# Attention of four batches as one sequence of 64 heads, with the dense work placed in slots between heads

**Profiler page.** One profiled execution on the slowest core, in us unless ns is written; L12 is line 12 of the kernel. 1 busy time (PEld: TensorE's weight loads), 2 busy tenths in 40 slices (PEclk: granted clock), 3 DMA queues, 4 the chain that ended last, 5 costly groups with the idle time before them and its releaser, 6 DMA issues.

```text
span 1485.5 us, 19925 instructions
## 1 busy us (share of the span) xinstructions
PE 1399.6 (94%) x6856; PEld 1129.8 (76%) x6856; DVE 869.6 (59%) x1938; ACT 537.3 (36%) x1185; POOL 182.4 (12%) x200
## 2 busy tenths in 40 slices
PE   7889989978998869999999999999999999999997
PEld 5667767866886647888888888888888888888885
DVE  5666486566657658754546554456454545544655
ACT  2773395277268325323122213112222212212321
POOL 2322131132213115510000000000000000000000
PEclk9989999989999979999999999999999999999999
DMA  7713550750473034400011100110200101110000
GB/s 262 188 34 115 189 138 28 223 170 18 127 233 80 0 115 124 117 29 29 15 57 35 65 0 1 43 56 2 70 30 1 36 8 57 65 36 1 33 11 29
DMA packets 50991, 106.70 MB, mean 72 GB/s; under 512 B 6048, under 2 KB 11936, under 8 KB 49232
## 3 DMA queue, kind: packets, MB, share of 16 engines
q1 hardware_dynamic: 50896, 105.56, 23.6%
HBM read 73.99 MB, written 31.56 MB: 71 GB/s over the span
## 4 chain that ended last, share of the span: by engine, by line
PE 61%; DVE 1%; ACT 0%; DMA 0%; issue 0%; SPq 0%; POOLq 0%; POOL 0%; DVEq 0%
PE acc L1343 23%; PE ring L1272 23%; PE ring L1332 12%; PE ring L1296 1%; PE ring L1319 1%; PE acc L1389 1%; PE acc L1362 0%; DMA stage<-in_Wsu 0%; PE ring L1414 0%; DVE stats L1543 0%; DVE stage L1539 0%; DVE h_lo L1484 0%; DVE g_lo L1503 0%; DVE h L1497 0%; SPq L1128 0%
## 5 line engine op out<-in xcount | busy, mean ns | idle before, releaser
L1245 ACT ACTIVATE ring<-ring,b_sw 128x512 f32<-128x512 f32 x128 | 84.7, 662 | 386.8 <-PE ring L1332 386.8
L1497 DVE TENSOR_TENSOR h<-h,ring 128x512 f32<-128x512 f32 x128 | 87.5, 684 | 214.8 <-ACT ring L1245 214.7
L1272 PE MATMUL ring<-x_parts_hi,w_up_hi 128*128 128x512 f32 x512 | 201.8, 394 | 1.7 <-DVE w_up_lo L1455 1.3
L1272 PE MATMUL ring<-x_parts_lo,w_up_hi 128*128 128x512 f32 x512 | 200.7, 392 | 0.0
L1272 PE MATMUL ring<-x_parts_hi,w_up_lo 128*128 128x512 f32 x512 | 200.0, 391 | 0.0
L1231 ACT ACTIVATE h<-ring,b_up 128x512 f32<-128x512 f32 x128 | 88.3, 690 | 216.0 <-PE ring L1272 198.9
L475 ACT ACTIVATE a_probs<-a_probs,a_ntop 128x512 f32<-128x512 f32 (+3 forms) x256 | 140.6, 552 | 31.1 <-DVE a_ntop L812 17.6
L808 DVE CUSTOM_DVE_ANT_0 a_probs<-a_s,a_dist 128x512 f32<-128x512 f32 (+3 forms) x256 | 110.2, 487 | 60.4 <-PE a_s L662 51.3
L1483 DVE CAST h_hi<-h 128x512 fp32r<-128x512 f32 x128 | 54.5, 426 | 129.4 <-ACT h L1231 129.3
L1272 PEld LDWEIGHTS ring<-x_parts_hi,w_up_hi 128*128 128x128 f32 x512 | 96.5, 188 | 23.7 <-DVE w_up_lo L1455 2.0
L1272 PEld LDWEIGHTS ring<-x_parts_hi,w_up_lo 128*128 128x128 f32 x512 | 96.6, 189 | 20.8
(11 more groups left out here) (213 smaller groups left out, 2715.9 us busy)
## 6 DMA issues: line engine op xcount, KB each, us to landing
qk_parts<-a_nat SPq DMA_DIRECT2D x32, 512.0 KB, 3.1
a_stack_q<-qk_parts SPq DMA_DIRECT2D x48, 256.0 KB, 5.1
a_stack_k<-qk_parts SPq DMA_DIRECT2D x48, 256.0 KB, 6.4
wb<-expert_weights SPq DMA_DIRECT2D x48, 256.0 KB, 3.6
a_probs_t<-in_xt SPq DMA_DIRECT2D x4, 1024.0 KB, 4.8
a_x<-in_x SPq DMA_DIRECT2D x4, 1024.0 KB, 8.5
x_rows<-a_x SPq DMA_DIRECT2D x16, 256.0 KB, 6.2
stage<-x_rows SPq DMA_DIRECT2D x16, 256.0 KB, 4.8
```

What stands on the lines that cost most here:

```text
L1245: act.activation(z[:], z[:], ACT.Silu, bias=b_sw[:, sw_of(u), m:m + 1]).then_inc(s_silu, 1)
L1272: mm = pe.matmul(bank(c, (f"h{m}", u))[:], w_up[a][:, u, k, m * P:(m + 1) * P], xt[b][:, k, :], start=(k == 0 and n == 0), stop=(k == KT - ...
L1497: dve.tensor_tensor(h[:, m, :], h[:, m, :], bank(c, (f"z{m}", u))[:], ALU.mult).then_inc(s_zread, 1)
```

**Timings so far.**

| what | value |
|---|---|
| time, median of 3 | 1486.11 us (1484.28 to 1487.4) |
| profiled execution | 1487.19 us, its span 1485.5 us |
| TensorE busy | 1399.6 us, 94% of the span |
| VectorE busy | 869.6 us, 59% |
| ScalarE busy | 537.3 us, 36% |
| GpSimd busy | 182.4 us, 12% |
| DMA | 106.70 MB, mean 72 GB/s |

**Computes.**

```
x = layernorm(x + attn(x));  x = layernorm(x + xattn(x, ctx));  x = layernorm(x + ffn(x))

attn:  qkv = x @ Wqkv + bqkv;  q, k, v = split(qkv), 16 heads of 32
       scores = q k^T / sqrt(32) - (i - j) * slope[h], -inf for j > i
       out = softmax(scores) @ v @ Wo + bo
xattn: query = ctx @ Wq^T + bq;  key = ctx @ Wk^T + bk        # 512 x 128 each
       attention = softmax(query @ key^T)                     # 512 x 512
       out[l, m] = sum_n x[l, n] * attention[m, n]
ffn:   2 rounds of 6 gated experts and 2 shared ones, I = 2048, residual
```

**Modification.** Attention becomes one unrolled sequence of steps T, 16 to a round, over all 64 heads and a fifth round without heads. `slots_at(T)` lists the dense work of step T: in round r, Q, K and V tiles for the coming heads of batches r and r + 1, and the whole tail of batch r - 1 (wo, x, x1t, e, at, xm), with its x2t in round r + 1. All of this work goes in turn through two PSUM banks (`slot`); the energies of the cross attention and the transposed tiles, which had other banks before, too. A prologue holds only Q and K of two groups; V of the first batch comes in steps 3 and 4. The exponentials of a head come one step later on ScalarE, and the ring of probabilities has 3 places instead of 4. To make room, x1t shares the place of w_o and crosst that of w_v, whose split parts are kept in DRAM and read again for each following batch; the x2t tiles are stored from two small buffers. Weights and x are loaded and split in pieces of one k tile. The feed-forward part handles the batches in the order 0 to 3 instead of 3, 0, 1, 2, and its first input is read back from DRAM.

```diff
--- before.py
+++ after.py
-    RING = 4
+    RING = 3
     NP = 3
+    HEADS = B * NH
+    GROUPS = B * NG
+    STEPS = range((B + 1) * NH + 3)
+    LOADS = 16 * 2 * NP
...
+    def slots_at(T):
+        r, st = divmod(T, NH)
+        p, gg = r - 1, NG * r
+        own, tail, ahead = r < B, 0 <= p < B, r + 1 < B
+        keys = []
+        if st == 0 and own:
+            keys += [("q", gg + 2)]
+        if st == 1:
+            keys += [("k", gg + 2)] if own else []
+            keys += [("x2t", p - 1, 0), ("x2t", p - 1, 1)] if 0 <= p - 1 else []
+        if st == 2:
+            keys += [("x2t", p - 1, 2), ("x2t", p - 1, 3)] if 0 <= p - 1 else []
+        if st in (3, 4) and own:
+            keys += [("v", r, 2 * (st - 3)), ("v", r, 2 * (st - 3) + 1)]
+        if st in (5, 6) and tail:
+            keys += [("wo", p, 2 * (st - 5)), ("wo", p, 2 * (st - 5) + 1)]
+        if st == 7 and own:
+            keys += [("q", gg + 3), ("k", gg + 3)]
+        if st == 8:
+            keys += [("x", p, 0), ("x", p, 1), ("x1t", p, 0), ("x1t", p, 1)] if tail else []
+            keys += [("ob", 0)] if r == 0 else []
+        if st == 9 and tail:
+            keys += [("x1t", p, 2), ("x1t", p, 3)]
+        if st == 10 and tail:
+            keys += [("e", p, n) for n in range(TT)]
+        if st in (11, 12):
+            n = 2 * (st - 11)
+            keys += [("qk"[st - 11], gg + 4)] if ahead else []
+            keys += [("at", p, n), ("at", p, n + 1)] if tail else []
+        if st == 13:
+            keys += [("xm", p, 0)] if tail else []
+            keys += [("q", gg + 5)] if ahead else []
+        if st == 14 and tail:
+            keys += [("xm", p, 1), ("xm", p, 2)]
+        if st == 15:
+            keys += [("k", gg + 5)] if ahead else []
+            keys += [("xm", p, 3)] if tail else []
+        if T in SPREAD_AT:
+            keys.append(("inv", SPREAD_AT[T]))
+        return keys
+    SUMS_AT = {G * (g + 1): g for g in range(GROUPS)}
+    SPREAD_AT = {G * (g + 1) + 1: g for g in range(GROUPS)}
+    USE_AT = {G * g + G - 1 + LAG + 1: g for g in range(GROUPS)}
+    ATT_AT = {T + 1: g for T, g in USE_AT.items()}
+    PROLOGUE = [("q", 0), ("k", 0), ("q", 1), ("k", 1)]
+    KEYS = PROLOGUE + [key for T in STEPS for key in slots_at(T)]
+    SLOT = {key: n for n, key in enumerate(KEYS)}
...
+        x1t = w_o
...
-        ct = [stack[0][0][:, CT * a:CT * (a + 1), :] for a in range(2)]
-        crosst = stack[1]
...
+        stage = sb("stage", [P, KT, S])
+        shared = sb("shared", [P, 4, S], F32R)
+        x2t = [shared[:, 2 * n:2 * n + 2, :] for n in range(2)]
...
-        STEPS = range(NH + LAG + 2)
-        QK_AT = {0: [(0, 2, k) for k in range(KT)], 1: [(1, 2, k) for k in range(KT)],
-                 2: [(0, 3, 0), (0, 3, 1)], 3: [(0, 3, 2), (0, 3, 3)], 4: [(1, 3, k) for k in range(KT)]}
-        COPY_QK_AT = {st: (w, g) for st, tiles in QK_AT.items() for w, g, k in tiles if k == KT - 1}
-        SPLIT_QK_AT = {1: (0, 2), 2: (1, 2), 4: (0, 3), 5: (1, 3), 15: (0, NG), 16: (1, NG)}
-        SPLIT_CONTEXT_AT, XQK_AT = 12, {14: 0, 15: 1}
-        SUMS_AT = {G * (g + 1): g for g in range(NG)}
-        SPREAD_AT = {G * (g + 1) + 1: g for g in range(NG)}
-        USE_AT = {G * g + G - 1 + LAG + 1: g for g in range(NG)}
-        ATT_AT = {st + 1: g for st, g in USE_AT.items()}
-        def fillings(last):
-            keys = []
-            for st in STEPS:
-                if st in COPY_QK_AT:
-                    w, g = COPY_QK_AT[st]
-                    keys.append(("qk"[w], g))
-                if st in XQK_AT:
-                    keys.append(("x", XQK_AT[st]))
-                if st in SPREAD_AT:
-                    keys.append(("inv", SPREAD_AT[st]))
-            keys += [("wo", t) for t in range(TT)]
-            keys += [] if last else [("next", w, g) for g in range(2) for w in "qk"]
-            keys += [("xm", t) for t in range(TT)]
-            keys += [] if last else [("next", "v", t) for t in range(TT)]
-            return keys
...
+        def slot(key):
+            return ab[SLOT[key] % 2]
...
+            for gg in range(2):
+                store_parts(gg)
+                load_parts(gg)
+            for r in range(B + 1):
+                p, gg = r - 1, NG * r
+                if p >= 1:
+                    for t in range(TT):
+                        after(s_norm, 2 * TT * (p - 1) + TT + t + 1)
+                        sp.dma_start(x2_dram[(p - 1) * S + t * P:(p - 1) * S + (t + 1) * P, :],
+                                     x[:, t, :]).then_inc(s_x2out, 16)
+                if 0 < r < B:
+                    store_parts(gg + 1)
+                    load_parts(gg + 1)
+                    store_parts(gg + 2)
...
+                if 0 < r < B:
+                    after(s_a, filled(("xm", p, TT - 1)))
+                    if r < B - 1:
+                        for part in range(2):
+                            sp.dma_start(w_v[part][:].bitcast(F32), w_v_dram[part]).then_inc(s_wvin, 16)
+                    for part in range(2):
+                        sp.dma_start(w_o[part][:].bitcast(F32), w_o_dram[part]).then_inc(s_woin, 16)
...
+            for T in STEPS:
+                r, st = divmod(T, NH)
+                if 1 <= T <= HEADS:
+                    exponentials(T - 1)
+                if LAG <= T < HEADS + LAG:
+                    copy_turned(T - LAG, 1)
+                    copy_turned(T - LAG, 2)
...
+                for key in slots_at(T):
+                    evacuate(key)
+                if st in (9, 10) and r + 1 < B:
+                    for k in range(2 * (st - 9), 2 * (st - 9) + 2):
+                        split_x(r + 1, k)
...
+            for key in PROLOGUE:
+                fill(key)
             pe.wait_ge(s_prep, 3)
-            pe.wait_ge(s_vb, 1)
-            pe.wait_ge(s_win[4], 16)
-            for k in range(KT):
-                mm = pe.matmul(av[:], inv_sb[:, k * P:(k + 1) * P], x[:, k, :], start=(k == 0),
-                               stop=(k == KT - 1))
-            mm.then_inc(s_vwo, 1)
-            pe.wait_ge(s_wq, 7)
-            with pe.Fori(0, B - 1) as i:
-                entry(i, False)
-            entry(B - 1, True)
+            for T in STEPS:
+                if T < HEADS:
+                    score(T)
+                if T in USE_AT:
+                    values(USE_AT[T])
+                turning = LAG <= T < HEADS + LAG
+                if turning:
+                    turn_probs(T - LAG, 0)
+                    turn_probs(T - LAG, 1)
+                keys = slots_at(T)
+                for key in keys[:1]:
+                    fill(key)
+                if turning:
+                    turn_probs(T - LAG, 2)
+                for key in keys[1:]:
+                    fill(key)
...
+                for key in slots_at(T - 1) if T else ():
+                    if key in RAWS:
+                        high_raw(key)
...
+                if 0 <= p < B:
+                    if st == 7:
+                        dve.wait_ge(s_craw, 16 * p + 16)
+                        for c in range(CT):
+                            dve.tensor_copy(ct[0][:, c, :], stage[:, c, :]).then_inc(s_chi, 1)
+                        norm(2 * p)
+                    if st == 11:
+                        for t in range(TT):
+                            scale_cross(p, t)
+                if st == 0 and p >= 1:
+                    norm(2 * p - 1)
+                for n in WAFTER.get(T, ()):
+                    weight(n)
+                for key in slots_at(T):
+                    evacuate(key)
+                if st in (9, 10) and r + 1 < B:
+                    for k in range(2 * (st - 9), 2 * (st - 9) + 2):
+                        split_x(r + 1, k)
...
-                e = (i - 1) % B
...
-                    sp.dma_start(stage[:, t, :], x2_dram[e * S + t * P:e * S + (t + 1) * P, :]).then_inc(s_res[t], 16)
+                    sp.dma_start(stage[:, t, :], x2_dram[i * S + t * P:i * S + (t + 1) * P, :]).then_inc(s_res[t], 16)
```

More of the change, by code:

```diff
@@ L58, in attention, with filled, raw_of, turned_of @@
+    def filled(key):
+        return SLOT[key] + 1
+    def raw_of(key):
+        return RAWS.index(key) + 1
+    def turned_of(key):
+        return TURNED.index(key) + 1
+    def side(key):
+        return {"q": 0, "k": 1}.get(key[0], key[-1])
+    def raw_before(key):
+        old = [k for k in RAWS[:raw_of(key) - 1] if side(k) == side(key)]
+        return old[-1] if old else None
+    def turn_of(h, n):
+        return 3 * h + n + 1
     with ExitStack() as ctx:
@@ L105, in attention @@
         parts_dram = nc.dram_tensor("qk_parts", [2, P, 4, S], F32).ap()
-        ab = [bank(f"proj{n}") for n in range(2)]
+        w_v_dram = nc.dram_tensor("w_v_parts", [2, P, KT, H], F32).ap()
+        w_o_dram = nc.dram_tensor("w_o_parts", [2, P, KT, H], F32).ap()
+        ab = [bank(f"slot{n}") for n in range(2)]
         s3, s20, s1 = bank("s3"), bank("s20"), bank("s1")
@@ L146, in attention @@
```

(148 more changed lines are left out.)

856 lines of the change are left out of this document (351 added, 505 removed).

**Effect.** New time over old: 1.0554, so slower.

The kernel became slower. The changed kernel takes 1568.01 us (median of 4, 1567.95 to 1571.71), the kernel before took 1485.19 us beside it: a ratio of 1.0554, 95% interval 1.0533 to 1.0575, or 83 us more. The profiled execution's span is 1570.0 us, against 1485.5 us.

A forecast was written before the change was run, and what follows sets the result against it. TensorE was taken to bound attention, with idle time that dense tiles between heads would fill. Terms 31 + 92 + 232 + 106 + 80 = 541 us, 6 less than 547; forecast 1480 us, range 1453 to 1512.

The forecast's parts named there:

- Two full rounds: 114 us of TensorE work and some stalls ... 116 each: Second and third round of attention: 114 us of TensorE work plus stalls, above all in steps 8 to 12; 116 us each.
- The strongest objection of the forecast: In-order TensorE with two slots keeps each stall of steps 8 to 12; three rounds 8 us longer, 1504 us; slower: 0.38.
- The fourth round ... 106: Fourth round of attention: it lacks the four tiles ahead and so takes 106 us.
- the drain of 80 us: Attention's end, now also with x and energies and two banks for everything: 80 us, against 67 before.
- The first score at 31 us: Start of attention: first score at about 31 us instead of 40.5, since V no longer stands ahead of it.
- the first round of 92 us: First 16 steps of attention: 12 dense tiles (33 us) and heads at about 3.7 us, together 92 us.
- no change of the feed-forward part: Feed-forward part: TensorE is saturated there (928.7 of 938.5 us), so it stays as it was.
- no work is saved: Attention stage: the change removes no TensorE or ScalarE work, it only moves it.
- 114 us a batch, at full clock: Full batch in attention: TensorE busy 115.9 of 126 us before, about 114 had the granted clock been 1.00, not 0.96.

**Why the prediction was wrong.**

**Main cause.** The change moves TensorE's work but adds waits between the engines, and they come in two equal halves. Up to the last head's first score the kernel loses 42 us (522.1 us instead of 479.9), in its third and fourth round and in the steps with the cross attention's energies. Behind it it loses 43 us more (106.6 us instead of 63.4 until the feed-forward part begins). With the waits at the round starts gone, VectorE's work on the energies left out and the last batch kept on the chip, the kernel took 1510.8 us and its last head started at 465.9 us. So the runs account for 57 of the 83 us, and for all of the first half; but the kernel before does the work on the energies and is charged for it, so this comparison flatters the changed one. Of the second half the runs took away 8 to 10 us, and the rest is read from the trace.

**The start of the rounds, about 33 us.** The transposed results of a batch are now stored from two small buffers in the first steps of a later round, in between the heads. Two waits reach TensorE there through the two slots, 6.3 and 5.9 us in the third round. The first is VectorE's wait for the store of the q parts to land: 6.7 us, 1.6 with the 4 MB left out that are read back for w_v and w_o, and 6.5 with these reads moved to another queue, so it is the bytes and not the order behind them. Leaving them out made the first four steps of the third and fourth round 11 us shorter, though the time fell by only 3. The second is ScalarE's: the third transposed tile must wait until the first one's store has been issued, behind transfers of a step that has not yet come, and has landed. With the reads out and the stores reordered so that each stands where its data are ready, the kernel took 1555.5 us, and with four places instead of two buffers 1535.5 us: 32.5 us less in all. The first four steps of the two rounds fell from 86.3 to 52.8 us together, 26.4 us each, against 22.2 us in the second round, which has no such tiles. The forecast had no term for this at all: it priced the work of TensorE and ScalarE and took every transfer as hidden.

**"Two full rounds: 114 us of TensorE work and some stalls ... 116 each".** This is the term that failed. Even the second round, which has no transposed results of an earlier batch, took 127.6 us, and the third 144.1. The place was named rightly (steps 8 to 12, counted from 0 in a round, a head to each), the size was not: it was worked out as the load of the busiest engine, ScalarE with some 8 us a step. ScalarE was busy only 29.3 us in these five steps of the second round, which took 47.8, and the steps 10 to 12 took 29.9 us with no engine full. Leaving out 6 us of VectorE's work per batch (maxima and scaling) made the second round 118.3 us and the kernel 21 us faster. The strongest objection of the forecast, three rounds longer by 8 us and 1504 us in all, had the mechanism, and for each round about the size of this part; but beside it stood the waits at the start of the rounds and the drain, so the time passed 1504 us by 64.

**"The fourth round ... 106" and the drain of 80 us.** They took 138.1 and 101 us. The fourth has both kinds of waits, and it fell to 115.6 us in the kernel that took 1510.8. In the drain the cross attention's projections and energies, which stood among the heads before, follow one another with no heads between them. From the last head's first score to the feed-forward part TensorE is busy 61.0 us instead of 44.4 and idle 45.5 us instead of 19.0. It waits 4.1 us for GpSimd's low part of the attention, 6.4 for GpSimd's low part of the context, 2.4 for that of the projections, 7.4 for VectorE's norms and 14.1 for the first weights, and its clock is 0.75. Keeping the last batch on the chip, as the kernel before did, gave back 8 us. That the rest comes from the dependent order was not tested by a run.

**Not tested.** The largest single sum of TensorE's waits in attention, 18.0 us in 13 waits, is for VectorE's maxima, before the third tile of a head's transposed probabilities. The change put this tile into a bank of the scores; the kernel before had another for it and no such wait. 4.7 us of it fall in the first round, which was faster than forecast all the same, and 15.7 us were left in the kernel that took 1510.8. What the old bank would give back is open.

**What held.** The first score at 31 us (31.8), the first round of 92 us (86.4), no change of the feed-forward part, and that no work is saved. The shorter start, with V moved off the front and the weights loaded in pieces, brought 9 us; it was lost many times over.

**The clock.** The forecast took TensorE's work as 114 us a batch, at full clock. For the same instructions TensorE was busy 494.3 us instead of 469.9. The granted clock was 0.92 and 0.89 in the third and fourth round and 0.75 in the drain, against 0.95 to 1.00 and 0.83. It follows the waits: where they were taken away it rose (0.81 to 1.00 in steps 10 to 12 without the work on the energies), and TensorE's busy time fell to 474.0 us in the kernel that took 1510.8. A wait of 5.9 us thus costs more than 5.9 us: of the twelve matmuls of the V tile behind it the first seven came 0.41 to 0.60 us apart and lasted mostly 0.63 us, at a granted clock of 0.50, the lower of the two levels (1.2 GHz instead of 2.4); then they came 0.23 us apart and lasted 0.39. That is, by an estimate from these rows, 1.5 us more. The Trainium skill, "TensorE: Matmul & The Clock Gate", section "HAM oscillation — how this bites in real kernels", describes a kernel in which each group of matmuls behind a wait for a DMA starts at the lower clock. The V tile agrees: its wait ends in the landing of a store, and its matmuls start at 0.63 us instead of 0.39.

**What to carry to other kernels.**

When work is interleaved to fill an engine that runs in order, price not only each engine's load in a step but the round trip through the engines for each slot that the step needs: with two slots, every evacuation, and every store that an evacuation waits for, is on the path. An in-order DMA issuer is one of these engines: a store stands where its data are ready, not where its tile is listed, and a buffer that is read by a store needs as many places as tiles come in the time of landing. Add up the bytes of the steps in which transfers bunch, too: a mean of 80 GB/s over the kernel hid stretches at 341 GB/s. And look at the tail: work that the old order hid among other work may be the new end of the kernel.

**What was not expected of the hardware.**

The row of the transposed tiles' stores in the list of DMA issues of the kernel after (count, KB each, median us to landing):

```profile
x_transposed<-a_shared SPq DMA_DIRECT2D x32, 256.0 KB, 3.6
```

A store of 256 KB from on-chip memory to DRAM had a median of 3.6 us from issue to landing. With the stores reordered and the reads of w_v and w_o left out, ScalarE still waited 4.1 us for one, while the DMA engines were full (share 1.07, 348 GB/s). The Trainium skill, "DMA: Bandwidth & Descriptors", section "Anatomy of one DMA — SWDGE (gpsimd) path", gives about 2.0 us fixed plus the bytes at 436 GB/s for a DMA that is issued from GpSimd, by an estimate 2.6 us for this size. The stores here are issued from SyncE and share the engines with others, and the measured 3.6 us decides; no run here shows one from GpSimd.

The reads of up to 4 MB per batch cost 3 us of 1568 in the time, but some 5 us in the first wait of each of the two late rounds. Moving them to ScalarE's queue left that wait at 6.5 us instead of 6.7: a second queue did not make the bytes of the first land sooner.
